# An adaLN transformer block on 8 cores: the order of loads, splits and first projections in the head

**Profiler page.** The page is one execution under the profiler, slowest core; times in us unless marked ns, Lnnn a source line. Parts: engine busy times, 40 slices in busy tenths (PEclk is TensorE's granted clock), DMA queues, the critical chain, the costliest instruction groups (busy, mean ns, idle before and its releaser), DMA issues.

```text
span 220.5 us, 2806 instructions; the slowest of 8 cores (215.2 to 220.5 us)
## 1 busy us (share of the span) xinstructions
PE 186.4 (85%) x922; PEld 157.0 (71%) x922; DVE 175.1 (79%) x348; ACT 121.1 (55%) x226; POOL 123.3 (56%) x70
## 2 busy tenths in 40 slices
PE   7399399969799997999979959969957988793994
PEld 3098288759589787788868948958947766692783
DVE  2456763799999999999999999989997398997243
ACT  4156455654575767688577577576625554701320
POOL 0024311845437276779679869869934794694000
PEclk9958969999999999999999988988997699998598
DMA  4998999894401470296099059982002190000001
GB/s 86 238 267 229 304 288 334 201 295 172 149 3 50 140 225 13 59 324 239 3 299 313 7 169 290 322 316 97 0 1 98 25 379 26 3 0 0 0 0 48
DMA packets 10532, 33.15 MB, mean 150 GB/s; under 512 B 1299, under 2 KB 1939, under 8 KB 9622
## 3 DMA queue, kind: packets, MB, share of 16 engines
q1 hardware_dynamic: 10518, 32.98, 48.2%
HBM read 32.71 MB, written 0.26 MB: 150 GB/s over the span
## 4 chain that ended last, share of the span: by engine, by line
DVE 49%; issue 16%; PE 10%; ACT 9%; SPq 8%; DMA 7%; DVEq 0%; ACTq 0%
DVE wq_lo L615 8%; DMA wq_raw<-wq_dram 7%; ACT probs L933 4%; DVE probs L716 4%; DVE probs L708 4%; PE s_bank L587 3%; DVE q_cos L681 2%; DVE k_sin L664 2%; DVE k_cos L662 2%; DVE attn_lo L615 2%; DVE v_lo L615 2%; SPq L245 2%; DVE k_sin L663 2%; DVE pT_lo L615 2%; DVE wk_raw L852 2%
## 5 line engine op out<-in xcount | busy, mean ns | idle before, releaser
L1078 POOL TENSOR_TENSOR wo_lo<-wo_raw,wo_hi 128x1024 fp32r<-128x1024 f32 x15 | 40.6, 2713 | 11.3 <-ACT wo_hi L886 11.2
L933 ACT ACTIVATE probs<-probs,neg_max 128x512 f32<-128x512 f32 (+3 forms) x32 | 17.9, 560 | 37.4 <-DVE neg_max L708 37.4
L615 DVE TENSOR_TENSOR wq_lo<-wq_raw,wq_hi 128x1024 fp32r<-128x1024 f32 x15 | 28.6, 1907 | 3.8 <-ACT wq_hi L886 3.8
L1078 POOL TENSOR_TENSOR wv_lo<-wv_raw,wv_hi 128x512 fp32r<-128x512 f32 (+1 forms) x10 | 15.4, 1553 | 28.8 <-ACT wv_hi L886 28.8
L716 DVE TENSOR_SCALAR probs<-probs,row_inv 128x512 f32<-128x512 f32 (+3 forms) x32 | 24.5, 765 | 1.1
L886 ACT ACTIVATE wq_hi<-wq_raw 128x1024 fp32r<-128x1024 f32 (+1 forms) x18 | 19.8, 1105 | 3.4 <-DMA wq_raw<-wq_dram 3.4
L1078 POOL TENSOR_TENSOR wk_lo<-wk_raw,wk_hi 128x512 fp32r<-128x512 f32 x8 | 10.6, 1331 | 15.8 <-ACT wk_hi L886 15.8
L434 PE MATMUL t_bank<-ident,probs 128*128 128x128 f32 x80 | 15.2, 288 | 4.9 <-DVE probs L716 4.9
L886 ACT ACTIVATE pT_hi<-t_bank 128x512 fp32r<-128x512 f32 (+3 forms) x32 | 13.8, 430 | 8.0 <-PE t_bank L434 7.8
L615 DVE TENSOR_TENSOR pT_lo<-t_bank,pT_hi 128x512 fp32r<-128x512 f32 (+3 forms) x32 | 15.4, 483 | 3.2 <-ACT pT_hi L886 3.0
L886 ACT ACTIVATE wo_hi<-wo_raw 128x1024 fp32r<-128x1024 f32 x15 | 15.7, 1052 | 1.2 <-DMA wo_raw<-wo_dram 1.2
(11 more groups left out here) (271 smaller groups left out, 593.9 us busy)
## 6 DMA issues: line engine op xcount, KB each, us to landing
wq_raw<-wq_dram SPq DMA_DIRECT2D x16, 512.0 KB, 8.8
wo_raw<-wo_dram SPq DMA_DIRECT2D x15, 512.0 KB, 6.5
wmod_sb<-wmod_late_dram SPq DMA_DIRECT2D x4, 1024.0 KB, 6.8
start_sb<-wmod_sc_dram SPq DMA_DIRECT2D x4, 512.0 KB, 12.3
wv_raw<-wv_dram SPq DMA_DIRECT2D x8, 256.0 KB, 11.4
wk_raw<-wk_dram SPq DMA_DIRECT2D x8, 256.0 KB, 7.1
x_sb<-x_dram SPq DMA_DIRECT2D x4, 256.0 KB, 6.5
wv_raw<-w_dram SPq DMA_DIRECT2D x1, 1024.0 KB, 11.0
```

Of the source, the lines that this page charges most:

```text
L615: nc.vector.tensor_tensor(dst, src, as_f32(hi), ALU.subtract).then_inc(done, 1)
L933: nc.scalar.activation(probs[t][:, :], probs[t][:, :], ACT.Exp, bias=neg_max[:, t:t + 1], scale=-1.0, accum_out=row_sum[:, t:t + 1]).then_ ...
L1078: nc.gpsimd.tensor_tensor(parts[1][at], parts[RAW][at], as_f32(parts[0][at]), ALU.subtract).then_inc(done, 1)
```

**Old kernel.**

- time, median of 3 runs: 222.71 us (222.06 to 223.21)
- span of the profiled execution, core 6, the slowest: 220.5 us
- other cores of that execution: 215.2 to 218.7 us (core 2: 218.7, core 3: 215.4)
- busy: PE / VectorE / ScalarE / GpSimd: 85% / 79% / 55% / 56%
- chain that ended last: VectorE / issue / PE / ScalarE: 49% / 16% / 10% / 9%
- median landing time: wq (512 KB), modulation weights (512 KB), wv (256 KB): 8.8, 12.3, 11.4 us

**Reference program.**

```python
x = L0_attn_x                                   # (2, 512, 512)
mod = (silu(c) @ wmod).reshape(2, 6, 1, -1)
sa, ca, ga, sb, cb, gb = (mod[:, n] for n in range(6))     # ga, gb: kept at least 0.25 from zero
h = layernorm(x) * (1 + ca) + sa
x = x + ga * attention(h, wq, wk, wv, wo)       # causal, rotary, 32 query heads, 8 key/value heads of 128
h = layernorm(x) * (1 + cb) + sb
x = x + gb * (silu(x1) * x2 @ w3.T + b3)        # x1, x2 = halves of h @ w12.T + b12
```

**Modification.** The loads of the modulation weights move ahead of wq (slices 2 and 3 by three and five places), wv 1 and 3 each move ahead of a unit of wq. ScalarE makes the four slices of h ahead of most of the splits of wq. VectorE subtracts the low parts of wq units 0 to 2 after the last slice of h, not between the slices. TensorE turns and modulates slices 2 and 3 earlier, and takes keys and values of a slice ahead of its queries; the first query slices come after three key slices. No work is added or taken away.

```diff
@@ sync: order of loads
             load_sc(0)
+            sp.dma_start(ident[:, :], identity).then_inc(ident_in, 16)
             load_wv(0)
-            sp.dma_start(ident[:, :], identity).then_inc(ident_in, 16)
             load_sc(1)
+            load_sc(2)
             load_wk(0)
+            load_sc(3)
+            load_wv(1)
             load_wq(0)
-            load_wv(1)
-            load_sc(2)
             load_wv(2)
+            load_wv(3)
             load_wq(1)
-            load_sc(3)
-            load_wv(3)
@@ TensorE
             def first_v(k, tiles):
                 pe.wait_ge(h_hi, k + 1)
+                pe.wait_ge(wv_hi, k + 1)
...
             first_v(0, (2, 3))
             first_k(0)
+            scale_shift(2)
+            turn_x(2)
+            first_k(1)
+            first_v(1, range(NT))
+            scale_shift(3)
+            turn_x(3)
+            first_k(2)
             first_q(0)
-            for k in range(1, KC):
-                first_q(k)
-                first_k(k)
-                if k < KC - 1:
-                    scale_shift(k + 1)
-                    turn_x(k + 1)
-                first_v(k, range(NT))
+            first_q(1)
+            first_v(2, range(NT))
+            first_k(3)
+            first_q(2)
+            first_q(3)
+            first_v(3, range(NT))
             turn_q(0)
             project_k(1)
@@ VectorE
                 if k < KC - 1:
                     sum_scale_shift(k + 1)
                 h_low(k)
-                if k < KC - 1:
-                    wq_low(k)
+            for w in range(KC - 1):
+                wq_low(w)
             rotate_q(0)
@@ ScalarE
             modulate(0)
             wk_high(0)
+            modulate(1)
+            wv_high(1, 0)
+            modulate(2)
             wq_high(0)
-            wv_high(1, 0)
-            modulate(1)
             wv_high(2, 0)
+            modulate(3)
+            wv_high(3, 0)
             wq_high(1)
             nc.scalar.activation(table[:, :], eps_sb[:, :], ACT.Exp)
-            modulate(2)
-            wv_high(3, 0)
+            wk_high(1)
             wq_high(2)
-            modulate(3)
-            wk_high(1)
             wq_high(3)
```

**After the run.** Slower: a run takes 1.4% more time than it did.

The changed kernel takes 225.44 us (median of 4 runs, 224.18 to 227.06), the kernel before beside it 222.48 us. The ratio of the two is 1.0139, 95% interval 1.0079 to 1.0200: slower by 1.4%, or about 3.1 us. Run once more on another chip it gave 1.0095 (1.0052 to 1.0138).

What follows compares the result with a forecast made beforehand. A transfer was taken to pace the slow core's head; with it gone, the wq split sets the end. The slowest core's span goes from 220.5 to about 219.6 us, 0.9 less; predicted time 221.8 us, between 219.8 and 224.2.

Steps and rivals of the forecast that it cites:

- h becomes early: In the slow core's head, all modulation weights land ahead of wq, so h slice 3 is ready near 31 us.
- The split of wq then sets the end: On VectorE behind the last h: wq unit 0 is split at 32.2 us (31.0 + 1.2) and sets the end.
- The work behind the split: On TensorE, query, value and key slices behind the split take 6.3 us, so queries are ready at about 38.5 us.
- The slow core's gain: Slow core's query rotation, at 40.1 us before, comes at about 38.5 us: a gain of 1.6 us.
- The named way to slower: Load of wq unit 4 waits for first query unit, holding wv loads; 2 us late gives 224.3 us; slower: 0.25.

**Why the prediction was wrong.**

**The main cause.** The change puts the split of wq unit 0, the query weights that TensorE needs first, behind the last slice of h on VectorE, while TensorE, now ahead of the queries' weights, reaches the first query slice at 29.3 us (core 1). It stands idle for 3.94 us on every core, and the matmuls behind the gap then run at 1.2 GHz for 3.4 to 6 us. On the mean of the cores the query rotation, which opens the VectorE-bound rest, begins at 41.1 us and not at 37.3, the first scores at 49.9 and not at 46.1, and the kernel takes 1.4% longer (3.1 us). Moving only that split up by one slice of h, in the changed kernel, removed the idle time, brought the rotation to 35.8 us and the time to 0.9968 of the kernel before. On the chip of that run a kernel that kept the wait of 3.94 us, with only a load of wv moved, had 1.0108 (1.0027 to 1.0189). On another chip the changed kernel had 1.0095 (1.0052 to 1.0138), and with that load and the split both moved 0.9994 (0.9945 to 1.0044). Filling the idle time with useless matmuls, with the split as late as ever, brought the rotation to 39.3 us and the time to 1.0023 (0.9978 to 1.0069). So about half of the 3.8 us is the low clock behind the gap, and the rest comes with the late split itself.

**h becomes early: right.** The forecast was a last slice of h near 31 us in place of 38 on the slow core. Its low part ended at 30.9 us on core 1, and began at 29.3 on the mean of the cores, against 35.4 before.

**The split of wq then sets the end: right, but mis-sized.** The forecast took 1.2 us for it, the duration of a split on an engine undisturbed, and so 32.2 us as the start of the queries. It took 2.23 us, and they began at 33.28 on core 1. GpSimd had begun its own split of wv 0.05 us earlier (30.79 against 30.84 us) and was done at 32.05; where VectorE began first (27.30 against 27.65 us, in the kernel with the early split), VectorE took 1.22 us and GpSimd 2.01 in place of 1.28. The Trainium skill, "SBUF — State Buffer", section "Who interferes with whom", says that a VectorE instruction with two SBUF inputs contends with a GpSimd instruction that reads SBUF, that the port pair they share is an exclusive lock, and that the order of issue decides who blocks. The trace agrees in who waits; the delay here was 1.0 us, where a full block up to 32.05 would make it 1.2. On the mean of the cores the queries began at 32.4 us, near the forecast, but by luck: h came 1.0 us earlier than forecast (30.0 us), and the split took 1.0 us longer.

**The work behind the split was priced at the high clock: this is the step that failed.** The forecast counted 6.3 us from the first query slice to the rotation (two query slices, a value slice, a key slice and two query slices), at 0.70 us for a triple of matmuls and 2.8 for a value slice. It took 8.2 us (33.28 to 41.5) on core 1 and 8.7 us on the mean of the cores: on core 1 the first two query slices took 2.87 us in place of 1.40, the value slice 3.2 in place of 2.8, the rest as forecast. With the idle time filled, and the granted clock at 1.00, the same work took 6.6 us on the mean. The forecast had the weights at 32.2 us, but never asked how long TensorE, free from 29.3 us on on core 1, would then stand idle, nor what the clock does behind such a gap. Late split 1.1 us and low clock 1.9 us are together the 3.0 us between the forecast rotation at 38.5 and the 41.5 of core 1. The Trainium skill, "TensorE: Matmul & The Clock Gate", section "HAM oscillation — how this bites in real kernels", describes the same pattern, a loop in which an idle stretch is followed by matmuls at half clock; the trace agrees, with 0.43 us between matmuls behind the gap and 0.23 later.

**The slow core's gain: wrong in its size and its sign.** The core that a transfer had held (rotation at 40.1 us before) was to gain 1.6 us. In the changed kernel its rotation begins at 40.6 us, 0.5 us later. Not only the transfer had held it before: its granted clock was 0.72 from 28 to 34 us. The gain from earlier h was real and was spent on the same wait and clock as on the other cores, which lost 3 to 6 us where 0.9 had been forecast.

**The named way to slower: not what happened.** It was the load of wv held behind that of wq unit 4, with ScalarE late for the evictions (copies of finished products out of TensorE's banks). Its price was given as 224.3 us, though its own terms, 221.8 and 2 us of delay, add up to 223.8. ScalarE did wait, 5.7 us on core 1, but mostly beside TensorE's own delay: behind it, the first eviction still waited 1.0 us for a matmul. With the two loads exchanged the waits shrank, the scores came 0.6 us earlier, and no gain in time could be told (1.0108, 1.0027 to 1.0189).

**What stays open.** With the split early the rotation is 1.5 us earlier than before the change, but the scores are not (46.0 against 46.1 us). The 1.4 us that are lost between the two can be read from the traces, as means over the cores. The low part of the values begins 1.3 us after the rotation of the keys, where it followed at once before, as ScalarE waits 2 to 5 us for the second loads of wv ahead of it. GpSimd's split of wq now falls on the low part of the keys (1.96 us, 0.83 before) and no longer on the end of the rotation of the keys (0.97 us, 1.87 before), which is 0.2 us worse. Core 4 of the kernel with the early split:

```profile
42.21 2.38 POOL L1087 TENSOR_TENSOR wq_lo<-wq_raw,wq_hi 128x1024 fp32r<-128x1024 f32 x1
...
43.16 1.97 DVE L622 TENSOR_TENSOR kT_lo<-k_cos,kT_hi 128x512 fp32r<-128x512 f32 x1
```

No run moved that split of GpSimd. Issuing one of the loads of wv earlier changed nothing measurable in the time (0.9994, 0.9945 to 1.0044). The DMA engines are full in that stretch (shares 0.99 and 1.03 from 28 to 40 us on core 4), but it is argued, not shown, that the amount of data that has to land by then is the next limit. How the 1.4% divides between the wait and the low clock is open as well: the traces give each about half, the times leave more to the clock within wide intervals.

**What to carry to other kernels.**

When a reordering lets an in-order engine run ahead of its operands, write down for each queue the time at which it gets to the moved item and the time at which the item is ready. The gap on TensorE, here 3.94 us, was paid twice: once as the wait, and once as the matmuls behind it at the lower of the two clocks. It helped here to put the split into the idle time of its engine just ahead of its first use, not at the end of the queue. Where such a wait can't be removed, filling it with useless matmuls is worth a try: here it won back the second part, and the rotation began 1.8 us earlier. And change the load order and the order of the engines that take the loads together: the new load order alone (1.0167, 1.0091 to 1.0244) was no better than the whole change, as ScalarE then waited for a load that stood early in its old order.

**What the runs showed of the hardware that was not expected.**

On the second chip some cores held a mean granted clock of 0.81 for long stretches. Core 6 of the kernel with both edits:

```profile
60.00:100.00 40.00, 40.00 (x184) 35.57 (x183) 33.86 (x69) 26.84 (x52) 24.49 (x14) 0.81 0.41 123
100.00:140.00 40.00, 38.97 (x181) 34.48 (x180) 37.12 (x71) 27.75 (x54) 33.31 (x18) 0.81 0.57 174
```

TensorE was busy almost without a break there (40.00 and 38.97 of 40 us). In that execution cores 6 and 7 showed it from about 50 us and cores 0 and 1 from about 110 us on, the rest not. On the other chip the kernel with the early split alone showed it on cores 0, 1, 4 and 5 from about 110 us on. The Trainium skill, "TensorE: Matmul & The Clock Gate", section "Seeing it yourself", tells of a peak-current limit at 13/16 of the clock (81.2%) that takes a whole die; the figure agrees with the rows, while in these two executions it was pairs of cores and not all four of a die.

The idle time itself was 3.94 us on all eight cores in the profiles of the changed kernel on two chips, and 3.93 or 3.94 with the load of wv ahead, though the moment at which it began differed by up to 3 us between cores. So its length doesn't hang on when a transfer lands, only on the order of work on three engines.
